# VectorE's place for the router's second part, an earlier weight split and later expert loads in an eight-core transformer kernel

## What was changed

VectorE's loop calls `router_rest` behind `half` and `tile_product` and no longer ahead of them. The split of each layer's second expert (of the first three layers) moves from slot 144 to slot 143, on ScalarE and VectorE both. An expert's load for layer l is issued in layer l itself: at slots 66, 68, ... 80 of the layer, and at slots 5, 7, ... 19 of the last one. The wait inside `load_expert` stays.

```diff
+LOADS, LOADS_LAST, LOAD_STEP = 66, 5, 2
...
-    ("gu_split", 1): 144, ("ht", 0): 107, ("ht", 1): 110, ("ht", 2): 113,
+    ("gu_split", 1): 143, ("ht", 0): 107, ("ht", 1): 110, ("ht", 2): 113,
...
+EXPERT_LOAD = {FIRST[l] + (LOADS_LAST if l == LAST else LOADS) + LOAD_STEP * e: l * NE + e
+               for l in range(1, LAYERS) for e in range(NE)}
...
                 for i in backs_at(k):
                     store_tile(i)
-                m = main_at(k - LAG_DOWN, "gu")
-                if m and m[4] == 1 and m[1] < LAST:
-                    load_expert(GU[m] // 2 + NE)
+                if k in EXPERT_LOAD:
+                    load_expert(EXPERT_LOAD[k])
...
                 if u and UNIT[u] % 4 == 3:
                     row_recips(UNIT[u] // 4)
-                ev = side_at(k - 3)
-                if ev and ev[0] == "rt":
-                    router_rest(ev)
                 for i in pieces_at(k, 1):
                     piece_rotate(i)
...
                 if main_at(k, "tile"):
                     tile_product(TILE[main_at(k, "tile")])
+                ev = side_at(k - 3)
+                if ev and ev[0] == "rt":
+                    router_rest(ev)
                 if SLOTS[k]["gu_split"] is not None:
                     expert_low(SLOTS[k]["gu_split"])
```

## What the kernel has to compute

```python
def _moe(x, wr, wg, wu, wd):
    logits = x @ wr
    probs = jax.nn.softmax(logits, axis=-1)
    topv, topi = jax.lax.top_k(probs, K)                  # K = 2
    topv = topv / jnp.sum(topv, axis=-1, keepdims=True)
    comb = jnp.sum(jax.nn.one_hot(topi, E, dtype=x.dtype) * topv[..., None], axis=-2)
    out = jnp.zeros_like(x)
    for e in range(E):                                    # E = 8
        h = jax.nn.silu(x @ wg[e]) * (x @ wu[e])          # wg, wu: 128 x 256
        out = out + comb[..., e:e + 1] * (h @ wd[e])
    return out
...
for l in range(L):                                        # L = 4
    ...
    x = jnp.clip(res + _attention(h, ...), -100.0, 100.0)
    res = x
    h = _rms(x, ln2_w[l])
    x = jnp.clip(res + _moe(h, wr[l], wg[l], wu[l], wd[l]), -100.0, 100.0)
```

## Baseline

| what | value |
|---|---|
| time, median of 3 runs | 1368.93 us (1363.07 to 1372.47) |
| profiled execution, its own time | 1368.6 us |
| its span, slowest core (core 1) | 1366.9 us |
| spans of the other cores | 1330.4 to 1361.0 us |
| PE busy | 1215.0 us (89%) |
| DVE busy | 950.1 us (70%) |
| ACT busy | 947.5 us (69%) |
| chain that ended last | PE 52%, DVE 18%, issue 16%, ACT 8%, DMA 2% |
| expert loads (L943) | 32 of 384 KB, 3.4 us to landing |
| column swaps of the rotary step (L986) | 316 of 64 KB, 2.0 us to landing |

### One profiled run, no edit

The page is one execution under the profiler, slowest core; times in us unless marked ns, Lnnn a source line. Parts: engine busy times, 40 slices in busy tenths (PEclk is TensorE's granted clock), DMA queues, the critical chain, the costliest instruction groups (busy, mean ns, idle before and its releaser), DMA issues.

```text
span 1366.9 us, 25773 instructions; the slowest of 8 cores (1330.4 to 1366.9 us)
## 1 busy us (share of the span) xinstructions
PE 1215.0 (89%) x8118; PEld 962.0 (70%) x8118; DVE 950.1 (70%) x2423; ACT 947.5 (69%) x2386; POOL 178.0 (13%) x223
## 2 busy tenths in 40 slices
PE   7887799999998889989899988889998999788897
PEld 4666567777777767767677777667776778676676
DVE  6688889767545688887575458898875655567844
ACT  4656788878854578887687546888876774356864
POOL 3352000020013210000200132000002002320002
PEclk9998999999999989999999999999999999898998
DMA  5004121001001321110110013211001100131100
GB/s 159 2 1 126 53 52 42 18 24 45 28 9 46 91 72 49 44 35 23 42 28 20 17 55 92 68 53 42 26 21 43 36 11 26 48 93 36 36 9 5
DMA packets 47699, 58.89 MB, mean 43 GB/s; under 512 B 8912, under 2 KB 31696, under 8 KB 47568
## 3 DMA queue, kind: packets, MB, share of 16 engines
q1 hardware_dynamic: 46032, 54.10, 14.3%
q0 software_dynamic: 1536, 3.15, 0.8%
HBM read 30.28 MB, written 5.70 MB: 26 GB/s over the span
## 4 chain that ended last, share of the span: by engine, by line
PE 52%; DVE 18%; issue 16%; ACT 8%; DMA 2%; another core or an unknown queue 1%; SPq 1%; POOL 1%; ACTq 0%; DVEq 0%; POOLq 0%
PE ps_o L2507 12%; PE ps_t L2482 10%; PE ps_s L2463 6%; PE ps_s L2464 5%; ACT arena L1438 3%; DVE ps_s L1948 3%; PE ps_t L2548 2%; PE ps_s L2572 2%; PE ps_o L2410 2%; PE ps_s L2330 2%; DVE arena L864 2%; DVE arena L1601 2%; PE ps_s L2332 1%; PE ps_s L2331 1%; ACT arena L1415 1%
## 5 line engine op out<-in xcount | busy, mean ns | idle before, releaser
L1948 DVE CUSTOM_DVE_ANT_0 ps_s<-ps_s,masks 128x1024 f32<-128x1024 f32 (+7 forms) x416 | 320.7, 782 | 120.0 <-PE ps_s L2464 97.8
L1415 ACT ACTIVATE arena<-ps_t 128x512 f32<-128x512 f32 (+3 forms) x624 | 294.9, 516 | 126.2 <-PE ps_t L2482 115.0
L1438 ACT ACTIVATE arena<-ps_s,negmax 128x1024 f32<-128x1024 f32 (+7 forms) x416 | 321.7, 773 | 42.5 <-DVE negmax L1948 39.3
L2482 PE MATMUL ps_t<-ident,arena 128*128 128x128 f32 x1920 | 285.5, 277 | 23.9 <-ACT arena L1415 13.6
L2482 PEld LDWEIGHTS ps_t<-ident,arena 128*128 128x128 f32 x1920 | 223.5, 142 | 69.0 <-issue 47.5
L2463 PE MATMUL ps_s<-k_hi,qs 128*128 128x512 f32 (+2 forms) x624 | 244.7, 395 | 22.8 <-ACT arena L1438 16.5
L2507 PE MATMUL ps_o<-arena 128*64 128x256 f32 x1920 | 231.9, 386 | 5.2 <-issue 4.8
L2464 PE MATMUL ps_s<-k_lo,qs 128*128 128x512 f32 (+2 forms) x624 | 215.7, 355 | 0.0
L2507 PEld LDWEIGHTS ps_o<-arena 128*64 128x64 f32 x1920 | 131.6, 137 | 77.5 <-issue 22.7
L2463 PEld LDWEIGHTS ps_s<-k_hi,qs 128*128 128x128 f32 x624 | 119.6, 192 | 69.0 <-issue 49.7
L2464 PEld LDWEIGHTS ps_s<-k_lo,qs 128*128 128x128 f32 x624 | 120.1, 192 | 13.1
(11 more groups left out here) (309 smaller groups left out, 1961.3 us busy)
## 6 DMA issues: line engine op xcount, KB each, us to landing
arena<-arena SPq DMA_DIRECT2D x316, 64.0 KB, 2.0
arena<-w_experts SPq DMA_DIRECT2D x32, 384.0 KB, 3.4
wqkv<-w_attn SPq DMA_DIRECT2D x28, 192.0 KB, 2.4
wo<-w_o SPq DMA_DIRECT2D x28, 128.0 KB, 2.1
made<-arena SPq DMA_DIRECT2D x45, 64.0 KB, 1.5
gathered<-sent SPq DMA_DIRECT2D x9, 256.0 KB, 2.8
sent<-gathered SPq DMA_DIRECT2D x4, 256.0 KB, 6.5
gathered<-sent SPq DMA_DIRECT2D x3, 192.0 KB, 2.5
```

The costliest lines, as they stand in the source:

```text
L1415: act.activation(prob_t[:, quad, p, hh, k0:k1, :], ps_t[:, ch % 2, 0:(k1 - k0) * P].rearrange("p (k n) -> p k n", n=P), ACT.Copy).then_inc ...
L1438: act.activation(prob[:, n % R_PROB, 0:w], scores_of(n, 0, w), ACT.Exp, scale=-1.0, bias=negmax[:, n % R_ROW:n % R_ROW + 1], accum_out=row ...
L1948: dve.tensor_tensor_reduce(out=scores_of(n, 0, w), in0=scores_of(n, 0, w), in1=mask, scale=1.0, scalar=3e38, op0=ALU.add, op1=ALU.min, acc ...
L2482: ins = pe.transpose(ps_t[:, ch % 2, k % CT * P:(k % CT + 1) * P], prob[:, n % R_PROB, k * P:(k + 1) * P], ident[:, :])
```

## A guess before measuring

TensorE was taken to set the pace, waiting twice per sparse layer for VectorE; 3 us on TensorE and 1 us of clock, some 3.5 to 4 us in each of three layers, 11 to 12 us, gave 1357 us, range 1348 to 1366.

## Measured

The kernel needs nearly the same time, 0.48% less.

The changed kernel takes 1361.47 us (median of 20 runs) against 1369.65 us before (20 runs on the same chips); the ratio is 0.9952, with a 95% interval of 0.9934 to 0.9970. That is some 6.6 us, 0.5%, faster; the forecast was 12 us and a range of 1348 to 1366.

A forecast was written before the change was run, and what follows sets the result against it.

The forecast's parts named there:

- The main cause, order on VectorE: First three layers, last tile and second expert: TensorE's waits of 2.35 and 2.0 us shrink, second expert starts 3 us sooner.
- The clock: Behind the second wait, granted clock 0.58 for 5 us: with less idle time ahead, 1 us comes back per layer.
- The step that failed: Sum over the sparse layers: some 3.5 to 4 us in each of three, 11 to 12 us in all.
- A second step: End of the sparse part: last tile stored about 3 us sooner, so the gather doesn't hold the gain back.
- The loads: Expert loads moved into attention slots: they bring little and meet other swaps there; counted as nothing.
- the strongest counter-case: Attention: eight loads delay swaps, some 30 us on VectorE, half passed on; with the gain 1372 us, slower than before.

## Review

### Why the prediction was nearly right in its mechanism and too high in its sum

**The main cause, order on VectorE: right, and it makes the gain.** The kernel is faster because VectorE no longer takes the router's second part, 3.6 us of short steps, ahead of products for which TensorE waits, and splits the second expert's weights a slot sooner. The forecast said that TensorE waited twice for this in each of the first three layers: 2.35 us before the last tile's down product and 2.0 us before the second expert. The changed kernel has the first wait gone and the second at 1.83 us, within the 1.5 to 2 us foreseen, and it starts the second expert 3.3 us sooner, against 3 foreseen. The stage as a whole, from the last-but-one tile's product to VectorE's last expert half, is 11.6 us shorter over three layers on the quicker die, whose four cores take some 24 us less than the others, and 11.7 on the slower one (10.7 us between the slowest cores), where 11 to 12 us were forecast. Against a run with only the loads moved on the same chip, the quicker die's stage up to VectorE's third expert half was 10.0 us shorter with the router's move alone, 7.0 with the earlier split alone and 12.1 with the whole change, the last layer's router left where it was. The page "Perfetto Trace Analysis" of the Trainium skill says in its section "Tensor Engine Instruction (MATMUL, LD_WEIGHTS)" that VectorE and ScalarE run their queues strictly first in, first out; the trace agrees: before the change an operand ready at 427.4 us waited until 430.6 behind a router that nobody needed yet.

**The clock: right.** 1 us per layer was to come back from TensorE's lower level. TensorE's 512-column products of the stage at 1.2 GHz fell from 10 to 4 per core and layer (245 to 102 in all); one costs some 0.2 us more (start to start 0.43 us against 0.23 to 0.24), which makes 1.2 us. Other executions agree: 238 such products with only the loads moved, 77 in a second trace of the changed kernel. The Trainium skill's page "TensorE: Matmul & The Clock Gate" (section "Wait — 56ns, not 53.3ns?") gives 426.7 ns at the lower and 215.7 ns at the upper level for 512 columns; the trace agrees at the lower one and shows some 8% more at the upper.

**The step that failed: the sum had no term for the last layer.** The forecast counted three layers and was silent on the fourth, where the router's second part falls in the first expert's slot instead of the last tile's. There it had run free of charge while VectorE waited for the first silu, behind ScalarE's table load of 1.28 us. Put behind the first half it starts after 1.98 us of idle time, and the third half comes 1.4 us later on the quicker die and 1.5 on the slower. With the last layer's router alone back in its old place, the stretch from that layer's last attention unit to its third half took 19.5 and 19.4 us instead of 20.8 and 20.9. The Trainium skill's page "ScalarE: Activation LUTs" (section "What ACT_TABLE_LOAD costs") has 1283 ns for such a load, as measured here. It adds 1380 ns of drain, and here the measurement differs: in the first layer's stage a silu followed 1.29 us behind the start of a load (432.23 and 433.52), and ScalarE had been busy until just ahead of it.

**A second step missed part: that the gather wouldn't hold the gain back.** The gather's start did come sooner, by 2.3 to 2.9 us, but on the quicker die VectorE's additions of the gathered rows now fall in the time of GpSimd's additions, and one that takes 0.34 us alone lasted 2.12, ending just behind GpSimd's. Above 0.34 us each, the eight additions of a layer lost 0.0 to 1.1 us before and mostly 2.2 to 2.8 us after there. Between the fifth and the seventh half the quicker die took 0.8 and 0.9 us more than before in layers 1 and 2, and nothing more in layer 0; the 11.6 us include that. On the slowest core the additions lost 1.1 us a layer both before and after.

**The loads: right to count nothing, and the strongest counter-case didn't come.** Eight loads beside sixteen attention slots were to delay the column swaps by up to 30 us. With only the loads moved the kernel took 1.0000 times the time before (0.9972 to 1.0027). Their landing went from 3.4 to over 4 us, and VectorE's waits for swaps from 10.2 us to 11.6 on the slowest core, between the changed kernel with the loads put back and as it is, on one chip.

**What stays open.** Stage and last layer give -9.2 us between the slowest cores, and the trace's spans -7.2, with attention 1.6 us longer. The 20 runs give 6.6 us, with an interval of 4 to 9. Two different cores are compared there, at differing clocks (0.959 and 0.965), and the loads' new place may have a microsecond in it; the runs don't settle that. What each die keeps isn't settled either. With the last layer's router back in its place the quicker die, which doesn't set the time, gained 14.7 us (1338.7 to 1324.0) and the slower 8.7 (1357.8 to 1349.1); but on another chip the changed kernel gained 7.9 us on both (1335.1 to 1327.2 and 1355.7 to 1347.8), and with the loads put back 8.9 and 9.2.

### What to carry to other kernels

A block of short dependent steps that sits in an in-order queue ahead of work for the bottleneck engine can cost nearly its whole length (10.0 us in three layers here, of three times 3.6); move it behind that work, and move what follows it too, since several waits may hang on the same block, though their gains overlap. But check every place that the moved line serves: in one of them the block may have been filling a wait for nothing. A gain on all cores is worth only what the slowest core keeps.

### What the runs showed of the hardware

GpSimd's additions hold up VectorE's, where these read two inputs from SBUF. This is the timeline of core 1 after: VectorE's four additions of gathered rows (L2110, two inputs in SBUF), GpSimd's descriptor work (L1183) and its two additions (L1141).

```profile
438.63 2.91 DVE L2110 SCALAR_TENSOR_TENSOR x<-arena,wtop,x 128x128 f32<-128x128 f32 x4
438.79 1.00 POOL L1183 DMA_INDIRECT arena<-made,row_of  x1 [0.27 <-issue]
439.82 2.85 POOL L1141 TENSOR_TENSOR x<-x,arena 128x512 f32<-128x512 f32 x2
441.46 0.67 DVE L1989 TENSOR_TENSOR arena<-arena,ps_s 128x512 f32<-128x512 f32 x1
442.06 1.55 DVE L2110 SCALAR_TENSOR_TENSOR x<-arena,wtop,x 128x128 f32<-128x128 f32 x4
```

Four such additions take some 1.1 us undisturbed; here they took 2.91 and 1.55. In layer 1 of the same core one addition of VectorE's began 15.90 us behind the last-but-one tile's product and ended at 18.02, GpSimd's addition ran from 16.57 to 17.87; VectorE's half with an input in PSUM (L1989) kept its 0.67 to 0.69 us. The Trainium skill's "GPSIMD Engine Reference" says in its section "Specifications" that the two engines share SBUF interfaces, with contention where VectorE has two SBUF inputs; the trace agrees.

On the cores of the slower die something reaches the other engines late. ScalarE's weighing of an expert's output (L1466 before, L1470 after) waits for TensorE's product (L2548). These are the first expert's in layer 0, core 1 before:

```profile
441.07 1.95 PE L2548 MATMUL ps_t<-arena 128*128 128x128 f32 x16
448.43 1.14 ACT L1466 ACTIVATE arena<-ps_t,comb 128x128 f32<-128x128 f32 x4 [6.56 <-remote]
```

The record of the product ends at 443.0, and the weighing begins 5.4 us behind it; on core 7 after it was 2.1 us (443.4 and 445.5). On every core of the quicker die, before and after, it was at most 0.1 us in the first three layers. On the slower die it was up to 6.2 us, and over 0.1 us only with the first two experts of a layer. SyncE's load, waiting for the same product before, was released at 448.42 too, so the product's end reached both later than its record says; why, no run here shows. Over the three layers the lags of these two experts add up to some 12.7 us on the slowest core both before and after, against 0.2 us on a core of the quicker die. The slowest core's stage was longer than the quicker die's by 13.6 us before and 14.5 after. That the lags make this difference isn't shown, but it is the first place to look for what the slower die loses.
